# Last program of a graph network: later last steps, banks for groups of two chunks, one-hot matrices on ScalarE

**Profiler page.** How to read it: one execution, slowest core, us unless ns; L and a number is a source line. 1 busy time by engine, 2 the same in 40 slices (tenths; PEclk the granted TensorE clock), 3 DMA queues, 4 the chain that set the end, 5 groups by cost and what they waited for, 6 DMA issues and landing times. The chain is left out here.

```text
span 6608.0 us, 106371 instructions
## 1 busy us (share of the span) xinstructions
PE 4673.3 (71%) x26822; PEld 3708.8 (56%) x26823; DVE 3679.7 (56%) x7880; ACT 2266.0 (34%) x6216; POOL 3675.0 (56%) x3847
## 2 busy tenths in 40 slices
PE   5756666662999758888888825344777777777777
PEld 3334444441444447788877714223766666666677
DVE  7668888656666742222222279884555555555553
ACT  6532111111888423333333214321333333333334
POOL 3357777761777547777777718525444444444441
PEclk8877888775999988888888855556888888888889
DMA  3279999891666331111111200194323333233232
GB/s 111 73 243 309 300 303 307 284 270 32 204 195 194 113 101 32 33 32 32 32 32 32 30 6 0 40 290 123 86 85 86 87 85 85 85 86 87 85 88 65
DMA packets 466132, 787.08 MB, mean 119 GB/s; under 512 B 102040, under 2 KB 329512, under 8 KB 465627
## 3 DMA queue, kind: packets, MB, share of 16 engines
q0 software_dynamic: 155200, 394.25, 22.2%
q1 hardware_dynamic: 303483, 364.04, 17.2%
q10 hardware_dynamic: 7200, 26.22, 1.3%
HBM read 593.77 MB, written 203.28 MB: 121 GB/s over the span
## 5 line engine op out<-in xcount | busy, mean ns | idle before, releaser
L728 POOL DMA_INDIRECT es_got<-TAB,es_idx x1088 | 1063.9, 978 | 370.5 <-issue 315.2
L2680 POOL DMA_INDIRECT sx_got<-XN,sx_idx x833 | 801.7, 962 | 841.7 <-PE sx_SUMS L2910 601.4
L2842 ACT ACTIVATE sx_hT<-sx_HP,se_bias,se_scale 128x128 f32<-128x128 f32 x1568 | 633.1, 454 | 1199.1 <-PE sx_HP L2923 1169.3
L842 POOL DMA_INDIRECT es_got<-KV,es_idx x832 | 817.2, 982 | 275.8 <-issue 234.8
L2910 PE MATMUL sx_SUMS<-sx_got,sx_OL 128*128 128x256 bf16 x2499 | 382.7, 287 | 478.1 <-DVE sx_AGG L2744 416.3
L923 PE MATMUL es_QP<-Q,es_OLT 128*128 x1664 | 560.3, 495 | 173.8 <-ACT es_OLT L882 173.8
L1075 DVE COPY feats<-es_got 128x64 f32 (+1 forms) x272 | 55.6, 204 | 1046.0 <-DMA es_got<-TAB,es_idx 969.4
L2910 PEld LDWEIGHTS sx_SUMS<-sx_got,sx_OL 128*128 128x128 bf16 x2499 | 230.8, 101 | 612.9 <-DVE sx_AGG L2744 467.8
L1257 PE MATMUL ev_SP<-ev_W,ev_OL 128*128 128x264 f32 x1664 | 523.9, 438 | 54.4 <-DVE AGG L1240 23.8
L923 PEld LDWEIGHTS es_QP<-Q,es_OLT 128*128 128x128 f32 x1664 | 386.3, 243 | 296.7 <-issue 231.5
L2744 DVE TENSOR_TENSOR sx_AGG<-sx_AGG,sx_SUMS 128x256 f32 x833 | 351.0, 421 | 317.0 <-issue 200.0
(11 more groups left out here) (431 smaller groups left out, 8924.8 us busy)
## 6 DMA issues: line engine op xcount, KB each, us to landing
VE<-es_got SPq DMA_DIRECT2D x208, 512.0 KB, 5.2
ev_got<-VE SPq DMA_DIRECT2D x208, 512.0 KB, 3.5
YE<-es_y SPq DMA_DIRECT2D x200, 128.0 KB, 1.8
cb_y<-YE ACTq DMA_DIRECT2D x50, 512.0 KB, 5.2
es_got<-TAB,es_idx POOLq DMA_INDIRECT x1088
sx_got<-XN,sx_idx POOLq DMA_INDIRECT x833, 3.1
es_got<-KV,es_idx POOLq DMA_INDIRECT x832, 4.6
KV<-pj_kv SPq DMA_DIRECT2D x49, 256.0 KB, 2.0
```

The source lines that it names most:

```text
L728: nc.gpsimd.indirect_dma_start(got[:, slot, k, :], None, table, bass.IndirectOffsetOnAxis(ap=idx[:, slot, k:k + 1].bitcast(u32), axis=0)). ...
L842: nc.gpsimd.indirect_dma_start(got[:, slot, k, :], None, table, bass.IndirectOffsetOnAxis(ap=idx[:, slot, k:k + 1].bitcast(u32), axis=0)). ...
L2680: nc.gpsimd.indirect_dma_start(got[:, j, :], None, table, bass.IndirectOffsetOnAxis(ap=idx[:, parity, j:j + 1].bitcast(u32), axis=0)).then ...
L2842: last = s_.activation(hT[l][:, slot, j, :], HP[l][:, j * P:(j + 1) * P], ACT.Relu, bias=se.bias[l][:, e, j:j + 1], scale=se.scale[l][:, e ...
```

**Timings so far.**

| | before |
|---|---|
| median of 3 runs | 6646.88 us (6610.1 to 6674.32) |
| the profiled execution's own time | 6610.05 us |
| its span in the trace | 6608.0 us |
| busy over the span: TensorE, VectorE, ScalarE, GpSimd | 71%, 56%, 34%, 56% |
| busy in 5200 to 6200 us: TensorE, VectorE, ScalarE, GpSimd | 780.85, 514.34, 349.18, 425.57 us |
| TensorE clock granted over the span, mean | 0.82 |

**Task.**

```python
def _L1_gnn_ref(h, edge_index, W1, b1, W2, b2, eps, gamma, beta):
    agg = jax.ops.segment_sum(h[src], dst, num_segments=h.shape[0])   # 100,000 edges, 6,250 nodes, 256 wide
    z = (1.0 + eps) * h + agg
    z = jax.nn.relu(z @ W1 + b1) @ W2 + b2
    r = z + h
    return jax.nn.relu(layernorm(r) * gamma + beta)

def _L1_ffn_ref(x, ...):                                              # 8 experts, all of them for every row
    w = softmax(x @ Wr + br)
    h = relu(bn(x @ W1[e] + b1[e])); h = relu(bn(h @ W2[e] + b2[e])); y = h @ Wo[e] + bo[e]
    return sum_e y * w[e]
...
x = x + _L1_gnn_ref(_layernorm(x), edge_index, ...)
x = x + _L1_ffn_ref(_layernorm(x), ...)
```

**Modification.**

- VectorE's `one_hots` goes, and ScalarE gets one: per chunk `Abs(lo - iota)` into a new f32 tile `far`, then per group `Relu(1 - far)` into `OL`. ScalarE makes them one unit ahead of the product.
- The 17 chunks form 9 groups (1, 2, 2, ...) where they formed 8 (3, 2, 2, ...). A PSUM bank takes a group, 2 chunks of 256 columns; the two banks alternate by group.
- `back` of a tile moves from the end of a slot to after expert 1 of the next slot, the norm of the next tile from experts 0 and 1 to experts 2 and 3. The load of a tile's rows and the order of the small roots on GpSimd follow.

```diff
-SIZE = (3, 2, 2, 2, 2, 2, 2, 2)
-AT = (0, 3, 5, 7, 9, 11, 13, 15)
+SIZE = (1, 2, 2, 2, 2, 2, 2, 2, 2)
+AT = (0, 1, 3, 5, 7, 9, 11, 13, 15)
+GROUPS = len(SIZE)
...
+        def of_unit(v):
+            return (0, 1) if v == 0 else (v + 1,)
...
# VectorE
-            def one_hots(q, v):
...
-                V.tensor_tensor(OL[:, AT[v]:AT[v] + SIZE[v]], rows(iota[:, :], SIZE[v]), columns(lo[:, at], P),
-                                ALU.is_equal).then_inc(hot, 1)
...
-                    dve.wait_ge(collected, m + 1)
+                    if k == 0:
+                        dve.wait_ge(collected, m + SIZE[v])
...
-                    V.tensor_tensor(a, a, SUMS[(AT[v] + k) % 2][:, 0:D], ALU.add).then_inc(added, 1)
+                    V.tensor_tensor(a, a, SUMS[(parity + v) % 2][:, k, :], ALU.add).then_inc(added, 1)
...
                 for e in range(count):
-                    if e and before_last(s, LEAD):
-                        adds(s + LEAD, e, tag)
+                    if before_last(s, LEAD):
+                        adds(s + LEAD, 1 - half, e + 1, tag)
...
-                    if e == 0 and "norm" in kinds:
+                    if e == 1 and before_last(s, 1):
+                        iso.back(dve, norms["back"], c.link, 1 - half, x[:, 1 - half, :], back_number(s))
+                    if e == 2 and "norm" in kinds:
                         norms["norm"].ask(x[:, 1 - half, :])
-                    if e == 1 and "norm" in kinds:
+                    if e == 3 and "norm" in kinds:
                         norms["norm"].get(x[:, 1 - half, :], xn[:, 1 - half, :], root_number(s, "norm"))
...
                     if e == 7:
                         if "front" in kinds:
                             front(s + 3, 1 - half, root_number(s, "front"))
-                        if "back" in kinds:
-                            iso.back(dve, norms["back"], c.link, half, x[:, half, :], root_number(s, "back"))
...
# ScalarE
+            def one_hots(q, v, number):
+
+                if not isinstance(q, int) or q > 0:
+                    act.wait_ge(collected, chunk(q - 1, v) + SIZE[v])
+                if not isinstance(number, int) or number > 1:
+                    act.wait_ge(hot, number - 1)
+                for k in range(SIZE[v]):
+                    at = chunk(q, v) + k
+                    last = s_.activation(far[:, k, :], iota[:, :], ACT.Abs, scale=-1.0,
+                                         bias=lo[:, bass.ds(at, 1) if not isinstance(q, int) else slice(at, at + 1)])
+                last.then_inc(apart, 1)
+                act.wait_ge(apart, number)
+                s_.activation(OL[:, AT[v]:AT[v] + SIZE[v]], far[:, 0:SIZE[v]], ACT.Relu, scale=-1.0,
+                              bias=consts["ones"][:, 0:1]).then_inc(hot, 1)
...
                 for v in range(units):
...
+                    if v < units - 1 and before_last(s, LEAD):
+                        one_hots(s + LEAD, v + 2, s * GROUPS + (LEAD * GROUPS + v + 3))
+                    if v == units - 1 and before_last(s, LEAD + 1):
+                        for g in range(2):
+                            one_hots(s + (LEAD + 1), g, s * GROUPS + ((LEAD + 1) * GROUPS + g + 1))
...
# TensorE
-            def products(q, v):
-                pe.wait_ge(hot, q * units + (v + 1))
+            def products(q, parity, v):
+                pe.wait_ge(hot, q * GROUPS + (v + 1))
                 pe.wait_ge(gathered[v], q * (16 * SIZE[v]) + 16 * SIZE[v])
-                for j in range(AT[v], AT[v] + SIZE[v]):
-
-                    m = q * PER_TILE + (j if j == 0 else j - 1)
-                    if not isinstance(m, int) or m > 0:
-                        pe.wait_ge(added, m)
+                free_from = chunk(q, v - 1) if v else chunk(q - 1, GROUPS - 1)
+                if not isinstance(free_from, int) or free_from > 0:
+                    pe.wait_ge(added, free_from)
+                for k in range(SIZE[v]):
+                    j = AT[v] + k
                     for part in range(PARTS):
-                        last = mm(SUMS[j % 2][:, 0:D], OL[:, j, :], got[:, j, part * D:(part + 1) * D], start=(part == 0),
+                        last = mm(SUMS[(parity + v) % 2][:, k, :], OL[:, j, :], got[:, j, part * D:(part + 1) * D], start=(part == 0),
                                   stop=(part == PARTS - 1), skip_group_check=True)
                     last.then_inc(collected, 1)
...
                 for v in range(units):
                     if before_last(s, LEAD):
-                        products(s + LEAD, v)
+                        for g in of_unit(v):
+                            products(s + LEAD, 1 - half, g)
```

More of the change, by code:

```diff
@@ L2589, in neighbours_and_experts @@
         idx = sb("idx", [P, 2, PER_TILE], i32)
-        OL = sb("OL", [P, PER_TILE, P], bf16)
+        OL, far = sb("OL", [P, PER_TILE, P], bf16), sb("far", [P, 2, P])
         x, xn, xT = sb("x", [P, 2, D]), sb("xn", [P, 2, D]), sb("xT", [P, 2, 2, P])
@@ L2600, in neighbours_and_experts @@
         YP = [ps(f"YP{i}", [P, 2 * D]) for i in range(2)]
-        SUMS = [ps(f"SUMS{i}", [P, 512]) for i in range(2)]
-        (arrived, fetched, indexed, hot, collected, added, pool_aside, act_aside, bn_asked, bn_raised) = (
-            sem(n) for n in ("arrived", "fetched", "indexed", "hot", "collected", "added", "pool_aside", "act_aside",
+        SUMS = [ps(f"SUMS{i}", [P, 2, D]) for i in range(2)]
+        (arrived, fetched, indexed, apart, hot, collected, added, pool_aside, act_aside, bn_asked, bn_raised) = (
+            sem(n) for n in ("arrived", "fetched", "indexed", "apart", "hot", "collected", "added", "pool_aside", "act_aside",
                              "bn_asked", "bn_raised"))
@@ L2654, in _ @@
                 load(q, slice(q, q + 1), f"sx_load{q}")
-            for q in range(2, 4):
-                sp.wait_ge(iso.backed, q - 1)
-                load(q % 2, slice(q, q + 1), f"sx_load{q}")
+            sp.wait_ge(iso.backed, 1)
+            load(0, slice(2, 3), "sx_load2")
             def body(t, half, s):
                 tag = s if isinstance(s, int) else f"loop{half}"
+                if before_last(s, 3):
+                    sp.wait_ge(iso.backed, s + 2)
+                    load(1 - half, bass.ds(s + 3, 1) if not isinstance(s, int) else slice(s + 3, s + 4), f"sx_load_{tag}")
                 sp.wait_ge(ready, s + 1)
@@ L2664, in body @@
                 sp.free_register(tile.val)
-                if before_last(s, 4):
-                    load(half, bass.ds(s + 4, 1) if not isinstance(s, int) else slice(s + 4, s + 5), f"sx_load_{tag}")
                 sp.wait_ge(stored[half], t * 16 + 16)
@@ L2684, in _ @@
             for q in range(2):
-                for v in range(units):
+                for v in range(GROUPS):
                     gather(q, q % 2, v)
@@ L2688, in _ @@
                     se.scale_roots(pool, bn_asked, bn_raised, consts)
-            roots = iter((("front", 1), ("back", 2), ("front", 3), ("back", 4), ("front", 5), ("norm", 6)))
+            roots = iter((("front", 1), ("back", 2), ("front", 3), ("front", 4), ("norm", 5), ("back", 6)))
             for q in range(2, 4):
-                for v in range(units):
+                for v in range(GROUPS):
                     gather(q, q % 2, v)
-                    if v == 3 or v == 7:
+                    if v == 4 or v == 8:
                         kind, number = next(roots)
@@ L2701, in body @@
                 for v in range(units):
+                    if v == 3 and "norm" in kinds:
+                        norms["norm"].root(pool, minus_half, root_number(s, "norm"))
                     if v == 6 and "front" in kinds:
@@ L2706, in body @@
                     if before_last(s, LEAD + 1):
-                        gather(s + (LEAD + 1), half, v)
-                    if v == 0 and "norm" in kinds:
-                        norms["norm"].root(pool, minus_half, root_number(s, "norm"))
+                        for g in of_unit(v):
+                            gather(s + (LEAD + 1), half, g)
             slots(pool, body)
@@ L2719, in _, with adds @@
                 one.bind(dve, c.link)
-            def one_hots(q, v):
-                if not isinstance(q, int) or q > 0:
-                    dve.wait_ge(collected, chunk(q - 1, v) + SIZE[v])
-                at = bass.ds(chunk(q, v), SIZE[v]) if not isinstance(q, int) else slice(chunk(q, v), chunk(q, v) + SIZE[v])
-                V.tensor_tensor(OL[:, AT[v]:AT[v] + SIZE[v]], rows(iota[:, :], SIZE[v]), columns(lo[:, at], P),
-                                ALU.is_equal).then_inc(hot, 1)
[L2728 to L2732, removed]
+            def adds(q, parity, v, tag):
                 at = bass.ds(chunk(q, v), SIZE[v]) if not isinstance(q, int) else slice(chunk(q, v), chunk(q, v) + SIZE[v])
@@ L2749, in front, with back_number @@
                 iso.front(dve, norms["front"], c.link, half, bass.ds(q, 1) if not isinstance(q, int) else slice(q, q + 1), number)
```

(38 more changed lines are left out.)

**Estimate beforehand.** The prediction took TensorE, stopped by VectorE's additions, as the limit: a 41.7 us slot less 11 gives 30.7, but ScalarE's 29 to 32 us keeps it at 34. Over 46 slots this saves about 355 us: 6,290 us, range 6,205 to 6,400.

**After the run.** The kernel now needs 4.8% less time.

The changed kernel takes 6331.49 us (median of 5, 6279.98 to 6346.14); the kernel before takes 6646.88 us (median of 5, 6610.1 to 6674.32). The ratio to the kernel before is 0.9522, 95% interval 0.9475 to 0.957: 4.8% faster. The profiled execution took 6279.98 us with a span of 6278.2 us. TensorE is busy 73% of that span, VectorE 56%, ScalarE 43%, GpSimd 58%, and the mean granted clock is 0.837.

The account below looks back on a forecast made before the run.

Parts of the forecast that it names:

- main step: Last program: TensorE stands still 9.0 us a slot for VectorE's additions; the change removes the cause.
- a bank pair now holds two chunks: PSUM banks in the last program's slots: TensorE may therefore run one group ahead of VectorE's additions.
- Full removal gives 9.0 + 2.0 = 11 us.: Per slot: 9.0 us of TensorE's stops for additions and 2.0 us of slow clock behind them would go.
- the bound: Slot of 30.7 us if all TensorE's stops and the slow clock go; the prediction said it will not be reached.
- VectorE loses the one-hots, 3.5 us a slot.: VectorE's list in a slot: one-hot work of 3.5 us, plus the waits before it, goes.
- ScalarE becomes nearly as long, 29 to 32 us.: ScalarE's slot: hidden-layer activations 14.5 us, small ones 2.4, Abs and Relu 10 to 11, hops 2 to 4.
- The hops between Abs and Relu: ScalarE's semaphore hops between the two one-hot operations, claimed at 2 to 4 us a slot.
- I put the slot at 34 us.: Last program: slot falls from 41.7 to 34 us, a gain of 7.7 us in 46 slots, about 355 us.
- a stop of 5.53 us: TensorE's longest stop, at one slot's end, while VectorE does the last steps of two tiles; granted clock behind it 0.50.
- The start of the program stays.: Start of the last program, before its slots: paced by the gathers, claimed to stay as it was.

**Why the prediction was right, and where a step of it missed.**

The prediction gave 6,290 us, 6,205 to 6,400, faster with a chance of 0.93. The measured time is 6331.49 us (4.8% faster than 6646.88), inside the range. Its main step held: TensorE's stops for VectorE's additions shrank. Two other steps did not, and the nearness of the time is in part luck, as told below.

**The main cause.** TensorE stops less for VectorE's additions: 9.1 us a slot before, 3.6 us after, with the slot going from 42.1 to 35.3 us. The larger part comes from the PSUM banks that hold two chunks: with these banks and their 9 groups, and nothing else of the change, the kernel was 3.6% faster (which share is the new cut of the groups was not tried). With the later last steps too, and the one-hots still on VectorE, it was 5.1% faster; the later steps alone gave 0.9%. The prediction wrote that a bank pair now holds two chunks; it held two before and holds four now. With four, TensorE goes through a slot's start, a whole expert included, on work that needs no new addition, while VectorE is at its last steps: its longest stop there fell from 8.7 us to 6.4 us with the banks, and to 4.5 us with the whole change.

**"Full removal gives 9.0 + 2.0 = 11 us."** This held as a bound. The stops and the slow clock behind them go together: the stops fell by 5.5 us a slot and TensorE's busy time by 1.2 us, with the granted clock rising from 0.89 to 0.96. With VectorE's loop written as rounds of ten slots too, the slot fell by 9.5 us in all, the clock was 1.00, and TensorE's busy time was 30.8 us a slot, next to the 30.7 us of the bound.

**"VectorE loses the one-hots, 3.5 us a slot."** This step missed. VectorE's busy time did fall by 3.5 us a slot (21.6 to 18.1), but no gain in time can be seen from it. With the one-hots put back on VectorE and the rest of the change kept, the ratio was 0.9493 against 0.9522, not distinguishable; with the one-hots moved to ScalarE and nothing else, the kernel was 1.0% slower. The one-hot operations of 0.43 us had run while VectorE's queue loaded the registers for the next additions, 0.525 us a load. VectorE's own idle time before additions was 3.0 us a slot with them and 6.9 us without, which takes back the 3.5 us.

**"ScalarE becomes nearly as long, 29 to 32 us."** This step missed too. ScalarE's busy time is 0.675 x 35.3 = 23.8 us a slot, and it waits another 9.5 us for TensorE. The 32 hidden-layer activations take 360.6/28.4 = 12.7 us and not 14.5, since two in a row overlap. The hops between Abs and Relu, put at 2 to 4 us, are 13.5/28.4 = 0.5 us (the idle time before both). The price of the operations was well judged: 395 ns for an Abs and 508 ns for a Relu over 256 columns, 10.3 us a slot against the 10 to 11 us. With all of ScalarE's one-hot work left out of the slots the ratio was 0.9477 against 0.9522, not distinguishable, and the slot in the trace 0.8 us shorter. So ScalarE's list is no reason for 3.3 us.

The Trainium skill's page "ScalarE: Activation LUTs", section "What ACT_TABLE_LOAD costs", puts an activation whose bias is a value per partition at about 280 ns and 0.833 ns a column. An estimate by that page is 387 ns for 128 columns and 493 ns for 256; the traces agree to within about 3%, with 395 and 508.

**"I put the slot at 34 us."** It was 35.3. The prediction also set out from 41.7 us, the 24 slots in 1000 us; from the starts of the slots it is 42.1. It kept 3.3 us over its bound of 30.7 for ScalarE. What held the slot over the bound was mostly VectorE's jump back to its loop's head, a term that the prediction does not have: 4.3 us without an instruction in every second slot, where the chain of waits names the loop's line. With eighteen of these jumps fewer the kernel took 0.9357 of the time before in place of 0.9522, some 110 us, and the slot was 2.7 us shorter; of the 1.9 us that it still stood over the bound, 1.8 us are stops for additions. The jump was there before the change too, with 3.3 us. The prediction took the slot's end from a place without it, a stop of 5.53 us; at the slot's end before it, with the jump, TensorE stopped for 8.66 us. That the total came near is luck: a cost of ScalarE's that was for the most part not there stood in for one of VectorE's of about the same size.

**"The start of the program stays."** This held but for some microseconds. In the two profiled executions, from the clearing of the sums `AGG` to the first slot's gate operation, it took 135.1 us before (4451.1 to 4586.2) and 130.6 us after (4443.9 to 4574.5). From there to the last slot's gate operation it took 1976.3 and 1658.4 us, 317.9 us less.

**What to carry to other kernels.**

Where an engine stops for a buffer that another frees, ask first how far it may run ahead: two chunks more per bank pair, with the groups cut for it, were worth about four times what reordering the other engine's list gave alone (3.6% and 0.9%). Taking work off an engine while its queue loads registers gave nothing here, since the work had run under the loads; look at the "issue" idle time before the next operation. In a loop whose engines meet at semaphores, look at the first operation of each round for idle time that waits for nobody, and make the rounds longer on that engine alone if it stands on the path.

**What the runs showed of the hardware.**

- VectorE's jump back in a loop leaves about 4 us without an instruction: 89.8 us in 21 times (4.3 us) with rounds of two slots, 12.2 us in 3 times (4.1 us) with rounds five times as long, so between these two lengths it hardly differs. In the kernel before it was 39.1 us in 12 times, 3.3 us. Why it is shorter there, and what fills the time, stays open. The Trainium skill's page "Advanced Engine Details and Errata", section "Control Flow Timing", gives a compare-and-branch about 108 ns. In the trace of the changed kernel that entry takes 63 ns (median of 22), and 3.93 us stand between one of them and the next instruction of the loop's line, so for the cost of a round the measurement decides.
- Loading the positions of a group's chunks into VectorE's registers takes 0.525 us (median of 256 loads in the changed kernel). A VectorE operation of 0.43 us runs beside it: from the last operation before to the next addition it was 1.12 us with that operation and 1.06 us without.
- Two activations of 454 ns in a row end after 0.81 us: 758 of them in the kernel before, in pairs, kept ScalarE busy for 306.1 us, so they overlap by 0.1 us.
- TensorE's granted clock from 5000 to 6000 us was 1.00 with stops of 1.8 us a slot, 0.96 with 3.6 us, 0.97 with 4.8 us (the banks alone), 0.90 with 6.9 us (the later steps alone) and 0.89 with 9.1 us. So it does not follow the sum of the stops alone. In the work that followed a stop of 4.33 us, and in that which followed one of 5.53 us, stretches of 2 and 4 us stood at 0.50 (the 1.2 GHz level).
